# Result rows of a language-model layer: h1·(1 + r) − m·r by one ScalarE activation in place of a GpSimd addition

## The chip, the cores and the metric

The kernel runs on one core of a Trainium2 chip. The metric is the time of one execution in microseconds of that core; lower is better. Three runs of the kernel before are given.

## What is computed

For 8 sequences of 1024 tokens the reference looks up embeddings of width 512 (64 rows of the table are adapted first), and then runs one layer:

```
h  = embed(x)
h1 = h + attn(layernorm(h))          # a linear recurrence: 32 heads, 128 states each, then a gate and Wo
h2 = h1 + ffn(layernorm(h1))         # only for the 128 of 1024 tokens with the highest router logit
```

The code that is changed belongs to the last line. Of this kernel's names: `ffn` takes x2 = layernorm(h1) = (h1 − m)·r, with m the mean and r = 1/sqrt(var + eps) of each row, and adds its own input back in. So every result row is h1 + x2, and on the chosen 128 rows of a sequence the output of the two-layer network is added afterwards, by a scatter.

## The kernel before, in words

The order of work on every engine is written out by hand, and the engines meet only at semaphores. `passes` calls the body `one` for passes b = −2 to 9. Each pass has 32 steps (h = 0 to 31), one for each head, and works on up to four sequences at once, each at another stage:

- pre, of sequence b + 1: embedding rows are gathered, normalized and multiplied with Wx and Wg, in eight tiles of 128 tokens.
- ssm, of sequence b: for each head ScalarE makes u (Exp L498, then Ln L507), its square (L449) and the decay (L455), VectorE runs the scan (L911), and TensorE seeds the next head (L632) and contracts the states (L643).
- post, of sequence b − 1, for eight tiles t = 0 to 7. This is the stage of the change. It is in passes 1 to 8.
- ffn, of sequence b − 2: the router's ranks (VectorE, steps 0 to 5), the gather of the 128 rows and 16 chunks of weights (SyncE loads them at L280 and L284, TensorE uses them at L749 and L756).

Pass 1 has pre, ssm and post; passes 2 to 6 have all four; pass 7 has no pre; pass 8 has post and ffn only; pass 9 has ffn only. Passes 2 to 6 take some 200 us each.

A tile t of post goes like this, with step(t) = 6 + 3t:

- SyncE loads q_xd (the skip rows, L321) and q_gate (L322) at step(t) − 3 and q_h (the rows h, L326) at step(t) − 1. GpSimd makes q_gate at step(t) − 2 (L409, L413).
- TensorE transposes q_gate (L684) at step(t), ScalarE copies the high part (L525), VectorE subtracts the low part (L962), and TensorE multiplies with Wo (L613) at step(t) + 1.
- VectorE adds ps_b to q_h at step(t) + 2 (L1005), which gives h1 in q_h, and takes mean and variance (L1007, L1009). ScalarE makes r in rstd2 (L581, L583) at step(t) + 3.
- VectorE makes x2 at step(t) + 4 (L1014) and the router logit from it (L1020). x2 and q_h have two buffers each, by t % 2.
- GpSimd adds x2 to q_h at step(t) + 5 (L417). It works through its own queue in order: in the same step lies nothing else of post, but L409 and L413 of tile t + 2 are ahead of it, and in passes with pre also L399 (the skip rows).
- SyncE stores x2 (L331) and q_h (L333) at step(t) + 5. The load of q_h of tile t + 2 (L326) waits for these stores to land, and whatever stands behind it in SyncE's queue waits too: the loads of q_xd and of the weights.

For tile 7, step(t) + 4 and step(t) + 5 would be 31 and 32; both are cut to 31, so x2, the logit and the addition of tile 7 stand in the last step of the pass. Behind that step `close` follows: ScalarE copies db_raw (L462) and makes the last square and decay, VectorE runs scan 30, the low parts of db (L918, L919), the router's one_hot (L923) and scan 31.

In the profile x2 is written x, as buffer numbers are left out, and the scan's tile is called states.

Of the kernel before, what the change touches and what calls it, by code (L numbers as in the profile page):

```python
# [11 lines left out]
P = 128  # L12
# [49 lines left out]
def post_step(t):  # L62

    return 6 + 3 * t
# [12 lines left out]
def build(nc, ids, W, delta_t, train_row, train_col, Wx, Wg, bg, Wo, A_t, Dp, Wr, br, W1, b1_t, W2, b2, out):  # L77
# [7 lines left out]
    with ctx:  # L85
# [48 lines left out]
        q_gate, q_xd, q_h = sb("q_gate", [P, 2, DM]), sb("q_xd", [P, 1, DM]), sb("q_h", [P, 2, DM])  # L134
        yt_hi, yt_lo = sb("yt_hi", [P, KC, P], F32R), sb("yt_lo", [P, KC, P], F32R)
        x2 = sb("x2", [P, 2, DM])
        stats2, mv2, rstd2 = sb("stats2", [P, 2, 6]), sb("mv2", [P, 2, 2]), sb("rstd2", [P, 2])

        logit = sb("logit", [P, TILES])
# [48 lines left out]
        s_ql, s_qx = [sem("post_load_even"), sem("post_load_odd")], sem("post_load_xg")  # L188
        s_ym, s_yf, s_qt, s_yth, s_ytl = sem("y_gated"), sem("y_full"), sem("post_t"), sem("yt_hi_ready"), sem("yt_lo_ready")
        s_wo, s_h1, s_st2, s_mv2, s_ln2, s_rs2 = sem("wo_done"), sem("h1_ready"), sem("stats2_ready"), sem("mv2_ready"), sem("lnv2_ready"), sem("rstd2_ready")  # L190
        s_x2, s_lg, s_base = sem("x2_ready"), sem("logit_ready"), sem("base_ready")
        s_store = [sem("store_even"), sem("store_odd")]

        s_dg, s_lb, s_lr = sem("diag_ready"), sem("logit_bcast"), sem("logit_row_ready")
# [146 lines left out]
        def _(pool):  # L341
# [35 lines left out]
            def one(b, pre=False, ssm=False, before=False, post=False, ffn=False):  # L377
                for h in range(H):
# [21 lines left out]
                    if post:  # L400
                        for t in range(TILES):
                            n = TILES * (b - 1) + t
                            half = 4 * (b - 1) + t // 2
                            if h == post_step(t) - 2:

                                wait(pool, s_qx, 16 * (n + 1))
                                wait(pool, s_yr, 2 * GROUPS * b - 1 + t // 4)
                                g = q_xd[:, 0, :].rearrange("p (h d) -> p h d", d=HD)
                                pool.tensor_tensor(g, g, y[:, (b - 1) % 2, t, :].unsqueeze(2).broadcast_to([P, H, HD]),  # L409
                                                   ALU.add).then_inc(s_ym, 1)  # L410
                                wait(pool, s_ql[t % 2], 16 * (half + 1))
                                wait(pool, s_ym, n + 1)
                                pool.tensor_tensor(q_gate[:, t % 2, :], q_gate[:, t % 2, :], q_xd[:, 0, :],  # L413
                                                   ALU.mult).then_inc(s_yf, 1)
                            if h == min(post_step(t) + 5, H - 1):
                                wait(pool, s_x2, n + 1)
                                pool.tensor_tensor(q_h[:, t % 2, :], q_h[:, t % 2, :], x2[:, t % 2, :], ALU.add).then_inc(s_base, 1)  # L417
                    if ffn and h == FX_STEP:

                        wait(pool, s_ix, b - 1)  # L420
# [18 lines left out]
        def _(act):  # L439
# [27 lines left out]
            def one(b, pre=False, ssm=False, before=False, post=False, ffn=False, careful=False):  # L467

                for h in range(H):
# [105 lines left out]
                    if post:  # L575
                        for t in range(TILES):
                            n = TILES * (b - 1) + t
                            if h == post_step(t) + 3:
                                wait(act, s_mv2, n + 1)
                                q = t % 2  # L580
                                act.activation(rstd2[:, q:q + 1], mv2[:, q, 1:2], ACT.Ln, bias=eps_c).then_inc(s_ln2, 1)  # L581
                                wait(act, s_ln2, n + 1)
                                act.activation(rstd2[:, q:q + 1], rstd2[:, q:q + 1], ACT.Exp, scale=-0.5).then_inc(s_rs2, 1)  # L583
                    if ffn:
                        if h == FX_STEP + 1:
                            wait(act, s_ft, b - 1)
                            act.activation(fxt[:, :, :].rearrange("p k n -> p (k n)"), ps_f[:, :], ACT.Copy).then_inc(s_fxt, 1)
                        if h == chunk_step(HALF) - 1:
                            wait(act, s_hc, HALF // 2 * (b - 1))
                            act.activation(hid[:, :, :], hid[:, :, :], ACT.Gelu).then_inc(s_gelu, 1)  # L590
                            act.preload_act_table_set(NATURAL_LOG_EXP)
# [171 lines left out]
        def _(dve):  # L763
# [164 lines left out]
            def one(b, pre=False, ssm=False, before=False, post=False, ffn=False, careful=False):  # L928
# [17 lines left out]
                for h in range(H):  # L946
# [51 lines left out]
                    if post:  # L998
                        for t in range(TILES):
# [10 lines left out]
                            if h == min(post_step(t) + 4, H - 1):  # L1010
                                wait(dve, s_rs2, n + 1)
                                wait(dve, s_store[q], 32 * (4 * (b - 1) + t // 2))
                                wait(dve, s_base, n - 1)
                                dve.tensor_scalar(x2[:, q, :], q_h[:, q, :], mv2[:, q, 0:1], rstd2[:, q:q + 1],  # L1014
                                                  ALU.subtract, ALU.mult).then_inc(s_x2, 1)
                                wait(dve, s_x2, n + 1)
                                if t == 0:
                                    wait(dve, s_sl, b - 1)
                                wait(dve, s_lg, n)
                                dve.tensor_tensor_reduce(out=one_hot[:, 0:4, :].rearrange("p t c -> p (t c)"), in0=x2[:, q, :], in1=wr_row[:, :], scale=1.0,  # L1020
                                                         scalar=br_c, op0=ALU.mult, op1=ALU.add,
                                                         accum_out=logit[:, t:t + 1]).then_inc(s_lg, 1)
# [66 lines left out]
```

## Time and profile before

| | us |
|---|---|
| median of three runs | 1809.03 (1808.13 to 1810.55) |
| the profiled execution | 1816.09 |
| its span, first to last instruction | 1814.3 |
| mean granted clock of TensorE | 0.849 of full speed |
| busy: PE, DVE, ACT, POOL | 1336.1, 1423.4, 1351.1, 604.2 |
| chain that ended last: DVE, ACT, PE, issue | 30%, 26%, 21%, 19% |

PE is TensorE, DVE is VectorE, ACT is ScalarE, POOL is GpSimd, SP is SyncE. Busy time is summed over the whole span; what bounds the kernel changes several times within a pass, so the stretches have to be read one by one.

### The profile page before, as it was taken

The numbers are of one execution on the slowest core, as the hardware profiler recorded it, in microseconds if no ns is written. First come the engines' busy times: TensorE is split into PE (matmuls) and PEld (weight loads), VectorE is DVE, ScalarE is ACT, GpSimd is POOL, SyncE is SP. The second block draws the span as 40 slices with busy tenths as digits, with TensorE's granted clock in tenths as the row PEclk, the third lists the DMA queues.
The fourth block names the chain that finished last, engine by engine and source line by source line (L and its number), as shares of the span: only waits on it lengthen the run. The fifth ranks groups of instructions, "written<-read, shape, count | busy, mean of one in ns | idle before, by whom it ended". The sixth has DMA issues, their size and how long they took to land.

```text
span 1814.3 us, 26071 instructions
## 1 busy us (share of the span) xinstructions
PE 1336.1 (74%) x9282; PEld 931.6 (51%) x9282; DVE 1423.4 (78%) x1958; ACT 1351.1 (74%) x1985; POOL 604.2 (33%) x427
## 2 busy tenths in 40 slices
PE   1867758776698669885898669885999557837635
PEld 1645536553576347653675347643775246426332
DVE  6447779998997998888897888888897889873340
ACT  0479999997699869996799859995899859912101
POOL 3332115543343434433334333433352213222200
PEclk9988869987899869996899769996999678959858
DMA  3332113333265524553265424553365215425614
GB/s 118 128 94 70 47 49 120 124 117 106 66 202 152 163 71 151 169 175 108 77 189 167 159 70 138 171 163 111 102 201 164 88 37 165 154 85 181 203 48 127
DMA packets 140681, 228.09 MB, mean 126 GB/s; under 512 B 18244, under 2 KB 51524, under 8 KB 140520
## 3 DMA queue, kind: packets, MB, share of 16 engines
q1 hardware_dynamic: 128436, 205.02, 35.0%
q0 software_dynamic: 12080, 21.15, 4.5%
q8 instruction: 74, 1.21, 0.3%
q14 instruction: 91, 0.71, 0.1%
HBM read 156.74 MB, written 86.11 MB: 134 GB/s over the span
## 4 chain that ended last, share of the span: by engine, by line
DVE 30%; ACT 26%; PE 21%; issue 19%; DMA 2%; POOL 1%; DVEq 0%; ACTq 0%; SPq 0%; POOLq 0%
DVE states L911 10%; ACT decay L455 6%; ACT u L498 6%; ACT u L507 5%; PE ps_t L613 4%; PE ps_b L613 3%; PE ps_p L613 3%; DVE one_hot L869 3%; DVE one_hot L866 2%; PE ps_f L756 2%; PE ps_z L632 2%; DVE picked L936 2%; DVE one_hot L872 2%; PE ps_y L643 2%; ACT xt_hi L518 1%
## 5 line engine op out<-in xcount | busy, mean ns | idle before, releaser
L911 DVE TENSOR_TENSOR_SCAN states<-decay,states 128x1024 f32<-128x1024 f32 x256 | 616.6, 2408 | 29.3 <-ACT decay L455 29.3
L498 ACT ACTIVATE u<-ps_z 128x1024 f32<-128x1024 f32 x256 | 260.2, 1016 | 48.5 <-PE ps_z L632 45.0
L455 ACT ACTIVATE decay<-u,a_t 128x1024 f32<-128x1024 f32 x256 | 293.2, 1145 | 0.0
L632 PE MATMUL ps_z<-db_parts,head_sel 64*128 64x512 f32 x512 | 147.8, 573 | 181.4 <-ACT u L498 147.6
L409 POOL TENSOR_TENSOR q_xd<-q_xd,y 128x512 f32<-128x512 f32 x64 | 104.8, 1637 | 503.1 <-DMA q_xd<-skip 418.7
L507 ACT ACTIVATE u<-u 128x1024 f32<-128x1024 f32 x256 | 270.1, 1055 | 0.3
L449 ACT ACTIVATE states<-u 128x1024 f32<-128x1024 f32 x256 | 270.1, 1055 | 0.0
L643 PE MATMUL ps_y<-states,c_now 128*32 128x128 f32 x4096 | 162.9, 308 | 57.0 <-DVE picked L936 43.9
L632 PEld LDWEIGHTS ps_z<-db_parts,head_sel 64*128 64x128 f32 x512 | 54.3, 209 | 270.4 <-ACT u L498 190.0
L399 POOL TENSOR_TENSOR xn<-xn,dp_row 128x512 f32<-128x512 f32 x64 | 98.3, 1536 | 233.4 <-PE ps_x L662 232.9
L643 PEld LDWEIGHTS ps_y<-states,c_now 128*32 128x32 f32 x4096 | 122.4, 123 | 102.1 <-issue 77.4
L756 PE MATMUL ps_f<-ffn_w,hid 128*128 128x512 f32 x256 | 128.9, 628 | 18.4 <-DMA ffn_w<-W 13.7
L749 PE MATMUL ps_f<-fxt,ffn_w 128*128 128x128 f32 x1024 | 134.3, 287 | 7.5 <-ACT hid L554 3.5
L417 POOL TENSOR_TENSOR q_h<-q_h,x 128x512 f32<-128x512 f32 x64 | 91.1, 1423 | 144.1 <-DVE x L1014 144.0
L749 PEld LDWEIGHTS ps_f<-fxt,ffn_w 128*128 128x128 f32 x1024 | 128.1, 201 | 17.2 <-issue 7.5
L955 DVE TENSOR_TENSOR xt_lo<-ps_x,xt_hi 128x512 fp32r<-128x512 f32 x64 | 44.1, 689 | 116.7 <-ACT xt_hi L518 116.5
L413 POOL TENSOR_TENSOR q_gate<-q_gate,q_xd 128x512 f32<-128x512 f32 x64 | 113.4, 1772 | 19.2 <-DMA q_gate<-gates 11.8
L613 PE MATMUL ps_t<-wg_hi,xt_hi 128*128 128x512 f32 x256 | 116.8, 456 | 0.0
L373 POOL DMA_INDIRECT emb<-adapted,row_i x64 | 83.6, 1306 | 99.6 <-DMA emb<-W,id_i 87.7
L613 PE MATMUL ps_b<-wo_hi,yt_hi 128*128 128x512 f32 x256 | 111.5, 435 | 2.0 <-DVE yt_lo L962 2.0
L613 PE MATMUL ps_t<-wg_hi,xt_lo 128*128 128x512 f32 x256 | 108.6, 424 | 0.0
L613 PE MATMUL ps_t<-wg_lo,xt_hi 128*128 128x512 f32 x256 | 106.9, 418 | 0.0
(167 smaller groups left out, 2816.7 us busy)
## 6 DMA issues: line engine op xcount, KB each, us to landing
ffn_w<-W SPq DMA_DIRECT2D x128, 512.0 KB, 4.3
embedded<-emb SPq DMA_DIRECT2D x64, 256.0 KB, 3.5
skip<-xn SPq DMA_DIRECT2D x64, 256.0 KB, 2.7
gates<-gate SPq DMA_DIRECT2D x64, 256.0 KB, 4.2
q_xd<-skip SPq DMA_DIRECT2D x64, 256.0 KB, 3.6
q_gate<-gates SPq DMA_DIRECT2D x64, 256.0 KB, 4.5
q_h<-embedded SPq DMA_DIRECT2D x64, 256.0 KB, 2.8
normed<-x SPq DMA_DIRECT2D x64, 256.0 KB, 4.4
```

What stands on the lines that cost most here:

```text
L409: pool.tensor_tensor(g, g, y[:, (b - 1) % 2, t, :].unsqueeze(2).broadcast_to([P, H, HD]), ALU.add).then_inc(s_ym, 1)
L413: pool.tensor_tensor(q_gate[:, t % 2, :], q_gate[:, t % 2, :], q_xd[:, 0, :], ALU.mult).then_inc(s_yf, 1)
L449: act.activation(x[:, h // GROUP % 2, h % GROUP, :], u[:, h % USLOTS, :], ACT.Square).then_inc(s_xa, 1)
L455: act.activation(a[:, h % ASLOTS, :], u[:, h % USLOTS, :], ACT.Exp, scale=a_t[:, h:h + 1]).then_inc(s_a, 1)
L498: act.activation(now, z, ACT.Exp).then_inc(s_zr, 1)
L507: act.activation(now, now, ACT.Ln, bias=1.0).then_inc(s_d, 1)
L613: last = pe.matmul(psum, lhs[:, k, :], rhs[:, k, :], start=(k == 0 and j == 0), stop=(k == KC - 1 and j == 2 and not more))
L632: pe.matmul(ps_z[:, half, :], head_sel[low:low + 2 * H, h:h + 1].broadcast_to([2 * H, P]), db_parts[low:low + 2 * H, :], start=False, stop ...
L643: last = pe.matmul(ps_y[BLK * q:BLK * q + BLK, P * j:P * j + P], cs[:, c % 2, BLK * k:BLK * k + BLK], x[:, g % 2, :, BLK * k:BLK * k + BLK ...
L749: last = pe.matmul(ps_f[:, col:col + P], w[:, k, P * f:P * f + P], fxt[:, k, :], start=(k == 0), stop=(k == KC - 1))
L756: last = pe.matmul(ps_f[:, :], hid[:, f, :], w[:, j, :], start=(f == 0), stop=(f == FT - 1))
L911: dve.tensor_tensor_scan(s, a[:, h % ASLOTS, :], s, 0.0, ALU.mult, ALU.add).then_inc(s_scan, 1)
```

## The change

GpSimd's addition is taken out. VectorE writes two numbers for each row into a new tile `res`, right behind x2: 1 + r, and −m·r. ScalarE computes q_h·(1 + r) − m·r in place, at the end of the post part of step(t) + 5. In ScalarE's queue this is behind the step's heads and, in steps 11, 14, 17 and 20, behind the copies of hid (L554). SyncE's code is the same, and the semaphore that its store of q_h waits for is now raised by ScalarE.

```diff
+        res = sb("res", [P, 2, 2])
...
-                            if h == min(post_step(t) + 5, H - 1):
-                                wait(pool, s_x2, n + 1)
-                                pool.tensor_tensor(q_h[:, t % 2, :], q_h[:, t % 2, :], x2[:, t % 2, :], ALU.add).then_inc(s_base, 1)
...
+                    if post:
+                        for t in range(TILES):
+                            n = TILES * (b - 1) + t
+                            if h == min(post_step(t) + 5, H - 1):
+                                q = t % 2
+                                wait(act, s_x2, n + 1)
+                                wait(act, s_res, 2 * n + 2)
+                                act.activation(q_h[:, q, :], q_h[:, q, :], ACT.Identity, bias=res[:, q, 1:2],
+                                               scale=res[:, q, 0:1]).then_inc(s_base, 1)
                     if ffn:
...
                                 dve.tensor_scalar(x2[:, q, :], q_h[:, q, :], mv2[:, q, 0:1], rstd2[:, q:q + 1],
                                                   ALU.subtract, ALU.mult).then_inc(s_x2, 1)
+                                dve.tensor_scalar(res[:, q, 0:1], rstd2[:, q:q + 1], 1.0, None, ALU.add).then_inc(s_res, 1)
+                                dve.tensor_scalar(res[:, q, 1:2], mv2[:, q, 0:1], rstd2[:, q:q + 1], -1.0, ALU.mult, ALU.mult).then_inc(s_res, 1)
                                 wait(dve, s_x2, n + 1)
```

On GpSimd, in a pass with pre, the queue was this (L366 and L373 gather rows, L399 makes the skip rows, L409 and L413 make q_gate):

```order
L409 TENSOR_TENSOR q_xd<-q_xd,y 128x512
L413 TENSOR_TENSOR q_gate<-q_gate,q_xd 128x512
L373 DMA emb<-adapted,row_i 128x512 x2
L399 TENSOR_TENSOR xn<-xn,dp_row 128x512
L417 TENSOR_TENSOR q_h<-q_h,x 128x512
L409 TENSOR_TENSOR q_xd<-q_xd,y 128x512
```

The addition L417 stood behind three other pieces of work of its tile's neighbours. Now the queue has the same pieces without it:

```order
L410 TENSOR_TENSOR q_xd<-q_xd,y 128x512
L414 TENSOR_TENSOR q_gate<-q_gate,q_xd 128x512
L374 DMA emb<-adapted,row_i 128x512 x2
L400 TENSOR_TENSOR xn<-xn,dp_row 128x512
L410 TENSOR_TENSOR q_xd<-q_xd,y 128x512
```

On ScalarE the row now stands between the decay of one head (L453) and the Exp of the next (L496); here it is at the end of one step, and r of the next tile (L579, L581) follows a step later:

```order
L496 ACTIVATE u<-ps_z 128x1024
L447 ACTIVATE states<-u 128x1024
L505 ACTIVATE u<-u 128x1024
L453 ACTIVATE decay<-u,a_t 128x1024
L589 ACTIVATE q_h<-q_h,res 128x512
L496 ACTIVATE u<-ps_z 128x1024
L447 ACTIVATE states<-u 128x1024
L505 ACTIVATE u<-u 128x1024
L453 ACTIVATE decay<-u,a_t 128x1024
L579 ACTIVATE rstd<-mv,small 128x1
L581 ACTIVATE rstd<-rstd 128x1
```

So ScalarE does the row once in three steps, between two heads, and everything behind it in its queue moves back by it.

## Rows read from the trace of the kernel before

**Rows 1.** The page, part 1: busy us (share of the span) xinstructions of each engine.

```profile
PE 1336.1 (74%) x9282; PEld 931.6 (51%) x9282; DVE 1423.4 (78%) x1958; ACT 1351.1 (74%) x1985; POOL 604.2 (33%) x427
```

**Rows 2.** Busy by stretch: stretch, length, busy us of each engine, clock, DMA.

```profile
core 0: us, PE busy (x) PEld busy (x) DVE busy (x) ACT busy (x) POOL busy (x), PEclk, DMA share, GB/s
298.00:422.00 124.00, 96.58 (x748) 67.47 (x747) 122.72 (x132) 119.04 (x173) 55.69 (x32) 0.92 0.34 114
890.00:973.00 83.00, 75.66 (x600) 58.48 (x598) 70.52 (x82) 81.88 (x130) 33.33 (x21) 0.96 0.52 159
991.00:1029.00 38.00, 26.25 (x194) 14.17 (x192) 36.63 (x42) 31.36 (x42) 17.77 (x12) 0.88 0.48 152
1482.00:1591.00 109.00, 85.55 (x704) 59.29 (x702) 101.43 (x99) 105.41 (x137) 26.23 (x17) 0.88 0.44 140
```

**Rows 3.** Timeline of ACT: start, us, instruction, [idle before <- releaser].

```profile
318.50 0.29 ACT L563 ACTIVATE rstd<-mv,small 128x2 f32<-128x2 f32 x1 [1.13 <-DVE mv L984]
...
352.31 0.29 ACT L563 ACTIVATE rstd<-mv,small 128x2 f32<-128x2 f32 x1 [2.22 <-DVE mv L984]
...
422.38 0.29 ACT L563 ACTIVATE rstd<-mv,small 128x2 f32<-128x2 f32 x1 [1.29 <-DVE mv L984]
...
997.86 1.02 ACT L498 ACTIVATE u<-ps_z 128x1024 f32<-128x1024 f32 x1 [0.89 <-PE ps_z L632]
...
1021.53 0.29 ACT L563 ACTIVATE rstd<-mv,small 128x2 f32<-128x2 f32 x1 [1.85 <-DVE mv L984]
```

**Rows 4.** Lines L1020 and L417: times in ns min/median/max, first and last start.

```profile
L1020 DVE CUSTOM_DVE_ANT_0 one_hot<-x,wr_row,small x64: 750/752/3479, 311.1 to 1716.0; 128x512 f32<-128x512 f32 x64
...
L417 POOL TENSOR_TENSOR q_h<-q_h,x x64: 1257/1291/3287, 311.1 to 1716.1; 128x512 f32<-128x512 f32 x64
```

**Rows 5.** Timeline of POOL and DVE at the end of passes 2 and 4.

```profile
607.92 1.83 POOL L417 TENSOR_TENSOR q_h<-q_h,x 128x512 f32<-128x512 f32 x1 [1.03 <-DVE x L1014]
...
608.80 3.10 DVE L911 TENSOR_TENSOR_SCAN states<-decay,states 128x1024 f32<-128x1024 f32 x1
...
1022.05 1.27 POOL L417 TENSOR_TENSOR q_h<-q_h,x 128x512 f32<-128x512 f32 x1 [13.20 <-DVE x L1014]
...
1022.01 1.86 DVE L1020 CUSTOM_DVE_ANT_0 one_hot<-x,wr_row,small 128x512 f32<-128x512 f32 x1
...
1023.80 2.28 DVE L911 TENSOR_TENSOR_SCAN states<-decay,states 128x1024 f32<-128x1024 f32 x1
1026.11 0.68 DVE L918 TENSOR_TENSOR db_parts<-db_raw,db_parts 32x512 fp32r<-32x512 f32 x1
```

**Rows 6.** Groups by line: busy us, mean ns of one | idle before.

```profile
L455 ACT ACTIVATE decay<-u,a_t 128x1024 f32<-128x1024 f32 x256 | 293.2, 1145 | 0.0
L507 ACT ACTIVATE u<-u 128x1024 f32<-128x1024 f32 x256 | 270.1, 1055 | 0.3
L574 ACT ACTIVATE gate<-gate 128x512 f32<-128x512 f32 x64 | 40.4, 632 | 2.0
L858 DVE TENSOR_SCALAR small<-small 128x1 f32<-128x1 f32 x8 | 1.2, 154 | 0.3
```

**Rows 7.** Timeline of ACT near the end of pass 4.

```profile
1009.50 1.05 ACT L507 ACTIVATE u<-u 128x1024 f32<-128x1024 f32 x1
1010.44 1.14 ACT L455 ACTIVATE decay<-u,a_t 128x1024 f32<-128x1024 f32 x1
...
1022.08 0.63 ACT L462 ACTIVATE db_parts<-db_raw 128x512 fp32r<-128x512 f32 x1
```

**Rows 8.** The chain that ended last, in pass 8: start, us, what.

```profile
1697.52 1.07 POOL q_xd L409
...
1699.98 1.23 POOL q_h L417
...
1701.23 4.00 DMA out<-q_h
...
1705.65 5.77 DMA ffn_w<-W
```

**Rows 9.** Timeline of DVE and of SP in pass 8.

```profile
1692.01 0.54 DVE L1014 TENSOR_SCALAR x<-q_h,mv,rstd 128x512 f32<-128x512 f32 x1
...
1698.94 0.47 SPq L331 DMA_DIRECT2D normed<-x  x1
```

More of the change, by code:

```diff
@@ L190, in build @@
         s_wo, s_h1, s_st2, s_mv2, s_ln2, s_rs2 = sem("wo_done"), sem("h1_ready"), sem("stats2_ready"), sem("mv2_ready"), sem("lnv2_ready"), sem("rstd2_ready")
-        s_x2, s_lg, s_base = sem("x2_ready"), sem("logit_ready"), sem("base_ready")
+        s_x2, s_res, s_lg, s_base = sem("x2_ready"), sem("residual_scale"), sem("logit_ready"), sem("base_ready")
         s_store = [sem("store_even"), sem("store_odd")]
```

## The prediction

> **What bounds the kernel now.** I read the busy times first. GpSimd is busy for a third of the span, VectorE for 78% and ScalarE for 74% [rows 1]: the addition leaves an engine with room and goes to one with little, so the stretches decide. In [rows 2], take the middle passes (2 to 6, all alike; pass 4 stands for them). From 890 to 973, steps 8 to 21, ScalarE is busy for 81.9 of 83 us and VectorE for 70.5: ScalarE sets the pace. Tiles 0 to 3 of post fall here (steps 11, 14, 17, 20). A stretch follows in which TensorE has no gap, and then from 991 to 1029 VectorE is busy for 36.6 of 38 us and ScalarE for 31.4: VectorE sets the pace, and tiles 5 to 7 fall there. ScalarE's last wait of the pass is for VectorE, 1.85 us [rows 3], and it is the measure of how far it is ahead. In pass 1 (298 to 422) and pass 7 (1482 to 1591) both engines are nearly full. In pass 8 no heads are left, and the chain goes through loads, GpSimd and stores [rows 8].
>
> Then I looked at what the addition does to its neighbours. The logit L1020 takes 0.75 us in the median and up to 3.48 [rows 4]. It starts where L417 starts: at 1022.01 it took 1.86 us beside an L417 of 1.27 us, and at 608.80 a scan took 3.10 us, where 2.28 is usual, with the L417 of 607.92 running into its start [rows 5]. So an L417 that meets a VectorE instruction with two inputs in SBUF costs VectorE 0.8 to 1.1 us.
>
> **The part on ScalarE.** 64 activations are added, 128x512 from SBUF to SBUF, with a tile as scale and a tile as bias. L574, of the same shape with numbers, takes 0.632 us. A scale from a tile costs L455 against L507 1.145 − 1.055 = 0.09 us [rows 6]. Two back to back overlap: L507 starts at 1009.50, takes 1.05, and the next starts at 1010.44, 0.11 us before it ends [rows 7]. The low bound is one such surcharge or none: 0.632 − 0.10 = 0.53 us. The high bound is two and no overlap: 0.81 us. I take two, with overlap: 0.71 us, since both operands come from a tile. Here the rows show the surcharge for one operand only.
>
> The Trainium skill, page "ScalarE: Activation LUTs", section "What ACT_TABLE_LOAD costs", says that each pointer operand adds about 93 ns; with one surcharge instead of two the row would cost 0.62 us, and the sum below would be 2 us lower.
>
> In a middle pass tiles 0 to 3 pay in full: 4 × 0.71 = +2.8 us, as there is no gap to hide it in. Tiles 4 to 6 lie ahead of ScalarE's waits of 0.89 and 1.85 us [rows 3] and hide in them nearly. Without that cover they cost up to 2.1 us more. Tile 7 stands behind the 1.85 us wait and ahead of L462, which VectorE's L918 waits for. L462 starts at 1022.08 [rows 7]; x2 is done by 1022.01, so with 0.2 us for res, 0.8 for the row and 0.6 for L462 it is done at 1023.6, and L918 stands behind scan 30, which after the relief ends at 1025.0. Hidden, with 1.4 us to spare.
>
> **The part on VectorE.** 128 instructions of 128x1 are added. L858 takes 0.154 us [rows 6]; they are independent, and the logit waits for x2 to land anyway. Bounds for the pair: 0 and 0.31 us. I take 0.1 us, of which tiles 5 to 7 count: +0.3. Taken away is the collision of L417: tile 7's logit falls from 1.86 to 0.75 (−1.1), in all five passes; tile 6's L417 costs the scan 0.82 us in two passes and the logit 1.1 to 1.5 in three, 1.1 in the mean. Tiles 0 to 4 meet ScalarE's or TensorE's stretch, where relief for VectorE is worth nothing.
>
> **The sum.**
> - Passes 2 to 6: +2.8 − 1.1 − 1.1 + 0.3, and +0.2 for what tiles 4 to 6 don't hide: +1.1 each, +5.5.
> - Pass 1: VectorE's relief is 8.0 us over tiles 0 to 6 (four logits at 1.1, the longest at 3.48 − 0.75 = 2.7 [rows 4], a scan at 0.8), but ScalarE's waits for it are 1.13 + 2.22 + 1.29 = 4.6 us [rows 3], and seven rows cost it 5.0. It becomes the bound at +0.4. At the end, x2 (0.55) and the logit (1.86) of tile 7 then come to lie beside ScalarE's work: −2.4. Together −2.
> - Pass 7: ScalarE has 109.0 − 105.4 = 3.6 us of gaps [rows 2] for seven rows of 5.0: +1.4, less 1.1 for tile 7: 0, rounded.
> - Pass 8: L417 stood behind L409 and L413 of the tile after next. For tile 5, x2 is done at 1692.55 [rows 9], and yet L417 ran only at 1699.98, behind the L409 that waited for its load; the store left at 1701.23, and the last weights, behind it in SyncE's queue, at 1705.65 [rows 8]. ScalarE is idle there, so the row is ready when SyncE comes to this store, soon after 1698.94 [rows 9]: −1.8 at once and, where the store lands sooner under less traffic, −2.5. The cycles ahead of it give −1 at most, as the row of tiles 1 to 3 waits behind the copies of hid (and delays the Gelu by 0.7). The last logit gives −1. Together −4.5; the bounds are −1 (the last logit alone) and −8.8 (6 × 1.28 of L417, and 1.1).
>
> Sum: 5.5 − 2 + 0 − 4.5 = **−1.0 us**. The profiled execution of 1816.09 us (span 1814.3) would become 1815.1; the median of the runs shown is 7 us under it, and the same difference gives 1809.03 − 1.0 = **1808.0 us**.
>
> **SyncE and GpSimd.** SyncE's store of q_h waits for ScalarE now. In the middle passes the row comes at the end of step(t) + 5, mostly before the late L417 came; nothing waits for it closely. GpSimd's gathers come earlier at the pass's end, as they no longer stand behind an L417 that waited 13.2 us for x2 [rows 5]. Their takers stand behind the router in VectorE's queue, so I give nothing for it.
>
> **Rivals.**
> 1. VectorE binds more than I say. Then pass 1 gains its whole relief of 8.0 + 1.1 less 0.8 for res (−8.3 instead of −2), pass 7 likewise (seven logits, 7.6 less 0.8, −6.8 instead of 0), together 13 us more: 1795. For it: VectorE is busy for 122.7 of 124 us in pass 1. Against: ScalarE has only 5 us of gaps there. A drain at its bound of −8.8 also belongs here (1804).
> 2. ScalarE sets the pace to the end of the pass: slower. Tiles 4 to 6 want 3 × 0.71 = 2.1 us, and relief moves VectorE forward by 1.1 before ScalarE's last wait, 3.2 in all, against waits of 0.89 + 1.85 = 2.7 [rows 3]. If these waits can't be used, since they only mirror work that moves along, each middle pass costs 3.2 more: 5 × 3.2 = +16, less 0.2 × 5 counted above: 1823. It decides from the point where the wait of 1.85 us is gone. Against it: 31.4 busy of 38 us in that stretch.
> 3. The collisions stay. The remaining 192 additions and products of GpSimd slide into the place of L417, and VectorE keeps its stretches; the relief of 2.2 us in each middle pass is lost, while GpSimd's late L417 in pass 8 still goes: 1808 + 11 = 1819. Against: in the last step nothing else of that kind stands in GpSimd's queue.
>
> The Trainium skill, page "GPSIMD Engine Reference", section "Specifications", has GpSimd and VectorE share their SBUF interfaces and contend where VectorE's instruction has two inputs in SBUF or runs in a two-port mode, whatever GpSimd computes: by it the other additions and products collide as L417 did, which is what rival 3 needs, and the trace agrees for L417 [rows 5].
>
> **How the numbers follow.** About 0.2% (3.6 us) can be told from no change. The forecast has 0.52, with a range of its own of 1803 to 1813 (the price of 0.53 to 0.81 us is worth 20 × 0.18 = −3.6 and 20 × 0.10 = +2 us, the drain the rest); of it 0.12 lies below 1805.4 and 0.03 above 1812.6. Rival 1 has 0.24, and 0.23 of it is faster by over 0.2%. Rival 2 has 0.14, rival 3 has 0.04, both slower. That the places all hide and nothing moves has 0.06, same. So faster 0.35, slower 0.21, same 0.44. The range is 1796 to 1815: it takes in most of rival 1 and leaves out rivals 2 and 3 for the larger part.
>
> **What would show it.** Right: L1020 at 0.75 us in nearly all of 64; scans still stretched beside L399, L409 and L413; the new row at 0.80 to 0.82 us; ScalarE's stretch of 83 us in a middle pass longer by 2.8; its wait for L984 near 0 to 0.5 us at the pass's end; the store of tile 5 in pass 8 within 1 us of its x2 store. Wrong: a pass that is shorter by over 1 us (rival 1), one longer by over 3 us with that wait gone (rival 2), or logits that still take 1.86 us (rival 3).

## The result, and the profile after

The changed kernel takes 1817.29 us in the median of five runs (1814.0 to 1819.98), the kernel before beside it 1808.9 us (1806.59 to 1810.55, five runs). The ratio is 1.0049 with an interval of 1.0032 to 1.0065: slower by 0.5%, where −1.0 us was forecast, and 2.3 us above the upper end of the range. A second round of runs gave 1.0069 (1.0052 to 1.0086).

The profiled execution is 1817.29 us with a span of 1815.5, so it stands at the median. The one of before that the prediction read was 1816.09 us, 7 us above its own. Trace against trace the change costs 1.2 us; run against run it costs 8 to 12. That difference is half of this case. (Of two kernels run side by side the text gives the difference of their medians, or the ratio times the median beside it; the two differ by some 2 us.)

The changed kernel's page, busy time by engine and the chain of waits; to be held against [rows 1]:

```profile
PE 1334.4 (73%) x9282; PEld 930.0 (51%) x9282; DVE 1375.4 (76%) x2086; ACT 1395.0 (77%) x2049; POOL 484.0 (27%) x363
...
ACT 36%; PE 22%; DVE 21%; issue 17%; DMA 2%; ACTq 0%; POOL 0%; POOLq 0%; DVEq 0%; SPq 0%
```

GpSimd lost 120 us, VectorE 48 (though it has 22 us of new small work), and ScalarE gained 44. ScalarE now has the largest share of the chain, 36% where it was 26%. The new instructions and the old logit, one line or group at a time (ns min/median/max):

```profile
L589 ACT ACTIVATE q_h<-q_h,res x64: 798/808/842, 317.7 to 1719.1; 128x512 f32<-128x512 f32 x64
...
L1023 DVE TENSOR_SCALAR res<-rstd x64: 139/146/149, 310.6 to 1718.8; 128x1 f32<-128x1 f32 x64
...
L1024 DVE TENSOR_SCALAR res<-mv,rstd x64: 196/204/209, 310.7 to 1718.8; 128x1 f32<-128x1 f32 x64
...
L1029 DVE CUSTOM_DVE_ANT_0 one_hot<-x,wr_row,small x64: 732/743/1606, 310.8 to 1718.9; 128x512 f32<-128x512 f32 x64
```

The row takes 0.81 us by itself and 0.70 to 0.71 in a busy sequence: at the end of pass 4 below, the row of 1014.82 is followed by the next start at 1015.53. L574, the same shape with numbers as operands, took 0.632 us [rows 6], so two pointer operands cost 176 ns, 88 each. The Trainium skill, page "ScalarE: Activation LUTs", section "What ACT_TABLE_LOAD costs", says 93 ns for each; the trace agrees. The logit's worst case fell from 3479 ns [rows 4] to 1606. Fifteen of 64 are still stretched, beside GpSimd's L400, L410 and L414, and the mean of all is 0.94 us where it was 1.20.

The same four stretches as in [rows 2], now of the changed kernel:

```profile
core 0: us, PE busy (x) PEld busy (x) DVE busy (x) ACT busy (x) POOL busy (x), PEclk, DMA share, GB/s
298.00:422.00 124.00, 95.67 (x747) 67.28 (x746) 116.19 (x149) 123.14 (x179) 40.92 (x29) 0.92 0.35 118
890.00:973.00 83.00, 72.90 (x566) 57.29 (x564) 66.11 (x88) 81.65 (x131) 23.57 (x18) 0.96 0.52 159
991.00:1029.00 38.00, 27.86 (x204) 15.26 (x202) 36.02 (x51) 36.20 (x49) 14.23 (x9) 0.92 0.61 190
1482.00:1591.00 109.00, 88.25 (x702) 60.17 (x694) 94.01 (x112) 108.18 (x140) 19.27 (x12) 0.89 0.43 141
```

In pass 1 the bound has changed hands: ScalarE 123.1 of 124 us, VectorE 116.2, where it was 119.0 and 122.7. At the end of a middle pass ScalarE is busy for 36.2 of 38 us where it was 31.4. Its timeline there (start, us, instruction, idle before and by whom ended) shows the room used up: the wait for mv, 1.85 us in [rows 3], is 0.22:

```profile
1014.82 0.81 ACT L589 ACTIVATE q_h<-q_h,res 128x512 f32<-128x512 f32 x1
1015.53 1.01 ACT L496 ACTIVATE u<-ps_z 128x1024 f32<-128x1024 f32 x1
...
1023.95 0.29 ACT L561 ACTIVATE rstd<-mv,small 128x2 f32<-128x2 f32 x1 [0.22 <-DVE mv L991]
...
1024.67 0.81 ACT L589 ACTIVATE q_h<-q_h,res 128x512 f32<-128x512 f32 x1 [0.19 <-DVE res L1024]
1025.39 0.61 ACT L460 ACTIVATE db_parts<-db_raw 128x512 fp32r<-128x512 f32 x1
```

**A ruler for all kernels.** Each pass was cut at the starts of four instructions of ScalarE that every kernel has: the first Exp of the pass, the Exp of step 11, the Gelu (step 20), the Exp of step 31, and the next pass's first Exp. The table gives the sums over passes 2 to 6, as differences from the profiled execution of the kernel before in the second round of runs (label again_before, span 1804.5 us), and the rest of the span in the last column. "Late" counts those of passes 2 to 6 whose way from the first Exp to the copy of fxt (the 128 gathered rows of the ffn stage, transposed; step 8) is over 61.5 us. The profiled execution of again_before is no neutral zero either: at 1806.21 us it is 3.5 us under the median of its own runs (1809.71).

| kernel | to step 11 | to Gelu | to step 31 | pass's end | rest | late |
|---|---|---|---|---|---|---|
| again_before, us | 364.5 | 285.3 | 281.8 | 58.2 | 814.6 | 1 |
| before, as predicted from | +4.0 | −0.7 | +0.5 | +2.6 | +3.4 | 2 |
| changed kernel | +5.5 | +13.3 | +4.2 | −9.5 | −2.5 | 3 |
| again_after | +7.8 | +13.1 | +4.5 | −9.3 | −2.5 | 4 |
| early_rows | +0.2 | +13.4 | +2.2 | +1.1 | +3.9 | 1 |
| late_rows | +5.0 | −0.2 | +3.4 | −11.1 | −5.0 | 3 |
| act_extra | −2.5 | +13.3 | +5.6 | −1.8 | +6.3 | 0 |
| no_row | +4.6 | −0.9 | +2.3 | −9.1 | −4.9 | 3 |
| fill_before | +4.7 | −0.6 | −0.7 | +4.0 | +1.8 | 3 |
| fill_late | +8.5 | −0.8 | +3.0 | −8.4 | −2.2 | 5 |
| delay_short | +4.4 | −0.5 | −0.2 | +9.7 | +2.6 | 3 |
| delay_long | +5.4 | +0.1 | −0.9 | +19.3 | +3.9 | 3 |
| tiles67 | +7.6 | −0.9 | +3.1 | −5.7 | −5.4 | 4 |
| late_p1 | +4.7 | −0.7 | +2.9 | −10.3 | −4.0 | 3 |
| after_delay_short | +3.5 | +13.1 | +4.7 | −2.4 | +0.8 | 2 |
| after_delay_long | +8.0 | +13.3 | +4.0 | +5.0 | +0.9 | 4 |

Two columns obey the change: rows of tiles 0 to 3 on ScalarE cost 13.1 to 13.4 us before the Gelu, in every kernel that has them and in no other, and where the additions of tiles 4 to 7 are off GpSimd and nothing delays VectorE, the pass's end gives 8 to 11 back. The column up to step 31 does so in part. It has 3 to 4.6 us more with late rows on ScalarE and 5.6 in act_extra, but 2.3 us more in no_row too, which has no row anywhere, and 2.2 in early_rows; so what the late rows themselves cost there isn't told apart. The first column is another matter. All that the change puts between the first Exp and step 11 is tile 0's res, 0.35 us of VectorE in step 10, and yet this column moves by up to 8.5 us, and by 5.4 in kernels without res (delay_long).

### The profile page after: what moved, and what is told of

It is laid out like the page before. It is cut to its first block, busy times and chain, and to the rows that moved or that the text cites. A ratio compares the mean times of both kernels' runs of the same rounds, so it can differ in the third digit from the quotient of the medians.

```text
span 1815.5 us, 26263 instructions
## 1 busy us (share of the span) xinstructions
PE 1334.4 (73%) x9282; PEld 930.0 (51%) x9282; DVE 1375.4 (76%) x2086; ACT 1395.0 (77%) x2049; POOL 484.0 (27%) x363
## 4 chain that ended last, share of the span: by engine, by line
ACT 36%; PE 22%; DVE 21%; issue 17%; DMA 2%; ACTq 0%; POOL 0%; POOLq 0%; DVEq 0%; SPq 0%
ACT decay L453 8%; ACT u L505 8%; ACT u L496 8%; DVE states L918 6%; PE ps_t L620 4%; PE ps_p L620 3%; PE ps_b L620 3%; DVE one_hot L876 3%; PE ps_f L763 2%; DVE one_hot L873 2%; PE ps_z L639 2%; PE ps_y L650 2%; DVE one_hot L879 2%; ACT hid L552 2%; ACT xt_hi L516 1%
## 5 line engine op out<-in xcount | busy, mean ns | idle before, releaser
L918 DVE TENSOR_TENSOR_SCAN states<-decay,states 128x1024 f32<-128x1024 f32 x256 | 592.5, 2314 | 30.7 <-ACT decay L453 30.4
L453 ACT ACTIVATE decay<-u,a_t 128x1024 f32<-128x1024 f32 x256 | 293.1, 1145 | 0.0
L496 ACT ACTIVATE u<-ps_z 128x1024 f32<-128x1024 f32 x256 | 260.0, 1016 | 30.2 <-PE ps_z L639 23.7
L410 POOL TENSOR_TENSOR q_xd<-q_xd,y 128x512 f32<-128x512 f32 x64 | 89.4, 1396 | 636.1 <-DMA q_xd<-skip 537.7
L400 POOL TENSOR_TENSOR xn<-xn,dp_row 128x512 f32<-128x512 f32 x64 | 92.9, 1452 | 284.6 <-PE ps_x L669 284.4
L969 DVE TENSOR_TENSOR yt_lo<-ps_b,yt_hi 128x512 fp32r<-128x512 f32 x64 | 44.1, 690 | 119.3 <-ACT yt_hi L523 119.3
L374 POOL DMA_INDIRECT emb<-adapted,row_i x64 | 89.6, 1400 | 104.3 <-DMA emb<-W,id_i 92.4
L943 DVE TENSOR_TENSOR picked<-ps_y,diag 128x512 f32<-128x512 f32 x128 | 86.5, 676 | 25.4 <-PE ps_y L650 16.4
```

The costliest lines, as they stand in the source:

```text
L374: pool.indirect_dma_start(emb[:, t % 4, :], None, adapted_dram, bass.IndirectOffsetOnAxis(row_i[:, TILES * b + t:TILES * b + t + 1], 0), b ...
L400: pool.tensor_tensor(xn[:, t % 2, :], xn[:, t % 2, :], dp_row[:, :], ALU.mult).then_inc(s_xd, 1)
L453: act.activation(a[:, h % ASLOTS, :], u[:, h % USLOTS, :], ACT.Exp, scale=a_t[:, h:h + 1]).then_inc(s_a, 1)
L496: act.activation(now, z, ACT.Exp).then_inc(s_zr, 1)
L918: dve.tensor_tensor_scan(s, a[:, h % ASLOTS, :], s, 0.0, ALU.mult, ALU.add).then_inc(s_scan, 1)
```

## The experiments

The kernel before and the changed kernel once more, on one chip with the two halves of the change. No edit.

> The kernel before, unchanged. Its profiled execution of 1816.09 us stood 7 us above the median of its runs, and that of the changed kernel stood at its median. Theory A (the trace of before was an unusual one): a second trace comes out near 1809 us, and the missing 7 us lie in the stretch from the first Exp of a pass to the copy of fxt, where TensorE sets the pace (61.6 us in each pass on average before). Theory B (profiling costs 7 us): it is again near 1816. Its ratio to before is 1.000 within 0.002.

Measured: 1809.71 us, ratio 1.0016 (1.0005 to 1.0027). The profiled execution took 1806.21 us, so profiling doesn't cost 7 us, and the trace that the prediction read was an unusual one. Of the 9.9 us between the two traces the stretch that theory A named has 4.0.

> The changed kernel, unchanged. Ratio 1.0049 again within 0.002. By both theories steps 8 to 20 of a middle pass take 2.80 us more than before (four rows at 0.70) and the end of the pass gives 2 to 3.5 us back. Theory A: this trace shows where the other 7 us of the difference in the medians lie.

Measured: 1819.37 us, ratio 1.0069 (1.0052 to 1.0086).

**Half of the tiles each.** GpSimd keeps its addition where on_act(n) is false, with a semaphore for each engine:

```diff
+def on_act(n):
+    t, p = n % TILES, n // TILES + 1
+    return t >= 4        # early_rows: t < 4
...
-                            if h == min(post_step(t) + 5, H - 1):
+                            if h == min(post_step(t) + 5, H - 1) and on_act(n):
```

> Rows of tiles 4 to 7 by ScalarE, of tiles 0 to 3 by GpSimd as before. Theory 1 (the place decides: ScalarE pays only in steps 8 to 21, where it sets the pace, and VectorE is relieved at the end of a pass): each of passes 2 to 6 is 2 us shorter than before, pass 1 and 7 1 to 2 us, pass 8 about 2 us, so 10 to 16 us faster, ratio 0.991 to 0.995. Theory 2 (a row on ScalarE costs its 0.70 us wherever it stands, as ScalarE sets the pace to the end of the pass): 28 rows in passes 1 to 7, 20 us less a relief of 2.2 us in each of 7 passes, so +2 to +6 us, ratio 1.001 to 1.003.

Measured: 1800.83 us, ratio 0.9971 (0.9956 to 0.9985).

> Rows of tiles 0 to 3 by ScalarE, of tiles 4 to 7 by GpSimd as before. Theory 1: +2.8 us in each of passes 2 to 6 and nearly so in 7, little in pass 1, so 14 to 18 us slower, ratio 1.008 to 1.010, and the two halves add up to the whole change within 4 us. Theory 2: 28 rows of 0.70 less the relief of tiles 0 to 3 in passes 1 and 7 (up to 10 us), +10 us, ratio 1.005.

Measured: 1826.36 us, ratio 1.011 (1.0095 to 1.0125).

By the medians the late rows alone are 7 us faster than before, the early rows alone 19 us slower, and −6.9 + 18.7 = +11.8 is what the whole change cost beside them (+11.7); by the ratios it is −5.2 + 19.9 = +14.7 against +12.5. So the loss sits in tiles 0 to 3. By the table it is the +13.4 us before the Gelu, and the early rows get no relief for it. That is 20 rows at 0.70 less 0.9, because pass 2 of again_before itself took 57.8 us there and not the 56.9 of its other passes. The late rows gave less than the 10 to 16 us that theory 1 expected of them.

**The cost without the relief, and the relief without the cost.** act_extra adds to the kernel before, at the place of the row:

```diff
+                            if h == min(post_step(t) + 5, H - 1):
+                                wait(act, s_spare, n)
+                                act.activation(spare[:, :], wr_row[:, :], ACT.Identity, bias=ones[:, 0:1],
+                                               scale=ones[:, 1:2]).then_inc(s_spare, 1)
```

> The kernel before, GpSimd's addition kept, and beside it one activation 128x512 a tile on ScalarE at the place of the new row (pointer scale and bias, into a spare tile that nobody reads). It has ScalarE's cost without any relief. Theory (the cost on ScalarE is 4 rows x 0.70 us before Gelu in every pass with expert layer, +0.5 us from step 24 to 31, nothing given back at the pass's end): +3 to +4 us in each of passes 2 to 6, +1 to +2 in 1 and 7, total +16 to +23 us over before. Rival A (the rows hide where VectorE binds, only tiles 0 to 3 cost): +11 to +14 us. Rival B (ScalarE had room): under +6 us.

Measured: 1828.42 us, ratio 1.0107 (1.0081 to 1.0132), +19 us (+17 by the medians). Rival B is out by far, and A by a little: the interval begins at +14.7. The group of the new activation in its trace:

```profile
L591 ACT ACTIVATE spare<-wr_row,ones 128x512 f32<-128x512 f32 x64 | 52.0, 812 | 0.0
```

52 us of work on an engine with 450 us of idle time cost 17 to 19 us. In its trace these are 13.3 us before the Gelu, 5.6 up to step 31 and 6.3 outside passes 2 to 6, less 1.8 at the ends and 2.5 in the first column.

> The kernel before without the addition of x2 on any engine (the output rows hold h1, so the addition is left out): relief of VectorE and GpSimd without ScalarE's cost. Theory (each pass's end comes 2.5 us earlier, but TensorE's clock then rises later in the router's steps and takes up to 2.7 us back in most of passes 3 to 7; the drain gives little): -3 to -10 us against before, with 60.4 us from a pass's first Exp to the copy of fxt in some passes and 63 in others. Rival (the relief lasts, nothing takes it back): -15 to -20 us. Rival (the relief is worth what late_rows showed and no more): -7 us with all passes fast at 60.4 us.

no_row leaves the addition out, so its result rows hold h1 and not h1 + x2. The two waits for the addition, on SyncE and on VectorE, go with it:

```diff
-                                wait(pool, s_x2, n + 1)
-                                pool.tensor_tensor(q_h[:, t % 2, :], q_h[:, t % 2, :], x2[:, t % 2, :], ALU.add).then_inc(s_base, 1)
...
-                                wait(dve, s_base, n - 1)
```

Measured: 1792.03 us, ratio 0.99 (0.9876 to 0.9923), −18 us in the runs. That is the first rival's number, not the theory's. Its profiled execution is the slowest of its six runs, 6 us over the median, with a late rise in three passes and +4.6 us in the first column. So the relief is real and lasts in most runs. That the clock always takes it back, as I had thought after the first four runs, is wrong.

The cost alone (+17 to +19) and the relief alone (−18 to −19) add up to about nothing, and the change cost 8 to 12. They needn't add up, for where both engines are nearly full the slower one counts: pass 1 is 6.3 us shorter in no_row and 1.3 longer in act_extra, and 1.6 shorter in the changed kernel, not 5.0. The small work for res and the late rises lie in the remainder too; no run here has res without the row, so its price stays open.

**What the first column is.** Take pass 4 in the kernel before (again_before) and in the changed one. First Exp and copy of fxt, kernel before:

```profile
826.29 1.02 ACT L498 ACTIVATE u<-ps_z 128x1024 f32<-128x1024 f32 x1 [3.72 <-PE ps_z L632]
...
886.67 0.60 ACT L587 ACTIVATE fxt<-ps_f 128x512 f32<-128x512 f32 x1 [0.32 <-PE ps_f L735]
```

The changed kernel:

```profile
827.75 1.02 ACT L496 ACTIVATE u<-ps_z 128x1024 f32<-128x1024 f32 x1 [1.79 <-PE ps_z L639]
...
890.84 0.60 ACT L594 ACTIVATE fxt<-ps_f 128x512 f32<-128x512 f32 x1 [0.96 <-PE ps_f L742]
```

60.4 us and 63.1. In between TensorE waits for the router's weights, with 3.6 us of work in 12, and then has work without a gap. The rows of the windows view from 6 us after the first Exp, and from 30 on (the third number from the end is TensorE's granted clock), in the kernel before:

```profile
832.00:838.00 6.00, 5.41 (x46) 2.69 (x45) 2.84 (x3) 5.74 (x8) 2.67 (x3) 0.74 0.36 107
856.00:868.00 12.00, 3.58 (x14) 2.91 (x13) 11.44 (x31) 4.44 (x6) 4.98 (x5) 0.50 0.37 111
868.00:874.00 6.00, 6.00 (x61) 5.09 (x60) 5.96 (x19) 3.11 (x5) 0.27 (x1) 0.78 0.00 0
874.00:880.00 6.00, 6.00 (x35) 4.09 (x38) 4.08 (x4) 5.97 (x10) 5.52 (x6) 0.82 0.46 131
```

and in the changed kernel:

```profile
834.00:840.00 6.00, 5.95 (x44) 3.08 (x45) 3.39 (x3) 4.88 (x7) 1.27 (x1) 0.60 0.48 151
858.00:870.00 12.00, 3.37 (x12) 2.92 (x13) 11.47 (x30) 3.58 (x4) 4.60 (x5) 0.50 0.36 110
870.00:876.00 6.00, 6.00 (x46) 5.55 (x48) 5.86 (x18) 3.12 (x5) 0.29 (x1) 0.50 0.00 0
876.00:882.00 6.00, 6.00 (x35) 4.18 (x27) 4.10 (x4) 4.54 (x8) 3.10 (x5) 0.69 0.23 68
```

In both the granted clock is 0.50, the 1.2 GHz level, in the 12 us in which TensorE mostly waits. In the kernel before it is already raised within the next 6 us (0.78 in the mean); in the changed kernel those 6 us pass wholly at 0.50, and the mean after them is 0.69. TensorE is busy for all of these 6 us and sets the pace, so the difference is lost to the pass: 2.7 us. Pass 5 of the changed kernel has the early rise again and takes 60.7 us; pass 3 has the late one and 62.8. The passes fall into two groups, 59.9 to 61.1 us and 61.7 to 63.4, over all kernels together, and the kernel before has both.

What tells the groups apart can be read from the changes of the granted clock in the sixteen traces, five passes each. TensorE's work comes back 37.9 to 39.2 us after the first Exp in every one of the 80 passes. The rise that serves it comes 42.1 to 44.2 us after the first Exp in the 36 early passes and 50.5 to 52.6 us in the 44 late ones, and never in between. It goes with the first rise behind the first Exp: where this one came after 8.0 to 9.7 us, 26 of 29 passes were early, and where it came after 10.3 to 11.3 us, all 26 were late (the other 25 passes, with a first rise elsewhere, are mixed, 10 early and 15 late). So what a pass loses hangs on where it stands against the changes of the clock. In the five traces where GpSimd adds tiles 6 and 7, the delayed kernels left out, 7 of 25 passes are late; in the seven where it doesn't, 25 of 35. These passes aren't independent, as each starts where the one ahead of it ends.

**Could work keep the clock up?** Four more matmuls in step 4, where TensorE waits:

```diff
+                            wait(pe, s_lr, 2 * (b - 1))
+                            for k in range(4 if b <= B else 0):
+                                pe.matmul(ps_f[:, 8:DM], ident[:, :], wr_row[:, 8:DM], start=True, stop=True)
                             wait(pe, s_es, b - 1)
```

> The kernel before, with four more matmuls of 128x504 (into unused columns of ps_f, read by nobody) on TensorE in step 4 of each pass, where it stands 8 us without work and waits for the router's weights. Theory (what the steps after the router cost is set by how late TensorE's clock rises from 0.50 to 1.00): the clock rises earlier in every pass, from first Exp to copy of fxt falls from 60.4 us by 1 to 4 us, total -5 to -20 us. Rival (the clock follows and does not lead, TensorE is not what sets the pace there): 0 to +3 us, or +2 to +10 if the four matmuls at half clock outlast the wait and the chip answers by throttling later work.

Measured: 1815.63 us, ratio 1.0034 (1.0017 to 1.0052).

> late_rows (rows of tiles 4 to 7 on ScalarE, 0 to 3 on GpSimd) with the same four matmuls in step 4. Theory (late_rows won 2.5 us at each pass's end and lost up to 2.7 of it in three of four middle passes by the clock): with the clock risen in every pass nothing is taken back, so it is 12 to 16 us faster than fill_before, where late_rows was 7 us faster than before. Rival (the stretch is not set by the clock): fill_late minus fill_before is -7 us as without the matmuls.

Measured: 1803.49 us, ratio 0.9961 (0.9945 to 0.9977), 12 us below fill_before.

The first expectation fell. Pass 4 of fill_before, the same windows:

```profile
856.00:868.00 12.00, 7.76 (x20) 4.27 (x19) 11.44 (x28) 4.53 (x7) 4.93 (x5) 0.78 0.39 109
868.00:874.00 6.00, 6.00 (x36) 5.55 (x38) 5.96 (x21) 2.53 (x5) 0.00 (x0) 0.50 0.00 0
```

The matmuls did raise the clock, to 0.78 in the 12 us, but when the work that sets the pace arrived it was back at 0.50 and the rise was late again (three late passes of five). They filled only the first half of the wait. TensorE's timeline, the filling and the end of the wait:

```profile
856.24 4.74 PE L724 MATMUL ps_f<-wr_row,ident 128*128 128x504 f32 x8
865.22 0.54 PE L726 MATMUL ps_f<-weigh,ones 128*128 128x1 f32 x2 [4.24 <-DVE weigh L887]
```

So 4.7 us of work that ends 4.2 us ahead doesn't cure it; work up to the end of the wait wasn't tried. The 12 us between the two filled kernels would fit the theory's 12 to 16, but with the lever not working they are no evidence for it.

**Does the length of a pass decide?** One reduction more on VectorE at the end of passes 1 to 6, result unused:

```diff
+                if pre and post:
+                    dve.tensor_reduce(spare[:, 0:3], wr_row[:, :].unsqueeze(1).broadcast_to([P, 3, DM]),
+                                      axis=AX.X, op=ALU.max)      # long: 6
                 if pre:
                     wait(dve, s_dbh, b + 2)
```

> The kernel before with one reduction of 3x512 elements more on VectorE (about 1.75 us, result unused) ahead of db_parts at the end of passes 1 to 6, where VectorE sets the pace: it makes each pass longer and changes nothing else. If time simply adds up (rival): 6 x 1.7 = +10 us. Theory (whether TensorE's clock rises 43 or 51 us after a pass's first Exp, worth 2.6 us, hangs on where the pass begins against changes of the clock that the kernel doesn't set, so the length of a pass decides how often the late case comes): more than the delay itself, +12 to +16 us, with the late rise in three or more of passes 2 to 6.

Measured: 1824.67 us, ratio 1.0087 (1.007 to 1.0103), +15.7 us by the ratio.

> The same with 6x512 elements (about 3.35 us). If time simply adds up: +20 us, 10 us over delay_short. Theory: the late rise is about as rare as in the kernel before, so less than twice the first: +17 to +20 us, 3 to 7 us over delay_short, not 10.

Measured: 1825.04 us, ratio 1.0084 (1.0068 to 1.01), +15.2 us. The profiled execution is 9 us above this median, so it is not the typical one. Of its +19.3 in the table 16.6 are the delays of passes 2 to 6. It has three late rises where the theory expected few.

The groups of the delay, from the traces of delay_short and of delay_long:

```profile
L918 DVE TENSOR_REDUCE spare<-wr_row 128x3 f32<-128x1536 f32 x6 | 10.3, 1722 | 0.0
```

```profile
L918 DVE TENSOR_REDUCE spare<-wr_row 128x6 f32<-128x3072 f32 x6 | 19.9, 3321 | 0.0
```

10.3 us of delay cost 15.7, and 19.9 us cost 15.2 (by the medians alone 16.3 and 16.7; expected 17 to 20). Time that simply adds up is out: the second 9.6 us cost next to nothing, and by the ends of both intervals no more than 5.5. The same two delays on the changed kernel:

> The changed kernel with the delay of delay_short (one reduction of 3x512 elements, 1.72 us, at the end of passes 1 to 6). On the kernel before the short delay cost 15.8 us, 5.5 more than 6 x 1.72. Without the clock's effect a pass of the changed kernel is already some 1.7 us longer than before, about where delay_short stood, so theory: this delay brings it to where delay_long stood, the late rise becomes rarer, and it costs less than itself: +3 to +8 us over the changed kernel (+12 to +18 against before). Rival (time adds up here, what delay_short showed was something else): +10 to +11 over the changed kernel (+19 to +22 against before).

Measured: 1824.59 us, ratio 1.0073 (1.005 to 1.0095), +13.2 us against before.

> The changed kernel with the delay of delay_long (3.32 us). Theory: two short delays beyond, the late rise is common again, as in the changed kernel itself, so the delay costs about what it is: +17 to +22 us over the changed kernel (+26 to +32 against before), three or more late rises in passes 2 to 6. Rival (the changed kernel's clock cost is a fixed one, and every delay only adds): the same +20, but with the short one at +10.

Measured: 1836.63 us, ratio 1.0142 (1.0117 to 1.0167), +25.7 us against before.

The changed kernel stood at +8.9 and +12.5, so 10.3 us of delay cost it 0.7 to 4.3 (by the medians alone 3.9 to 7.1), and 19.9 us cost 13 to 17 (16 to 19 by the medians; 17 to 22 were expected). Where the kernel before pays for the short delay more than its length, the changed kernel pays less. In the traces the ends of passes 2 to 6 are 7 us longer with the short delay, less than its 8.6, and the first column is 2.0 and 4.3 us shorter than in the two traces of the changed kernel, with two late rises where they have three and four. The rival of a fixed cost to which each delay adds, +19 to +22 against before for the short one, is out. How much of the missing time is the clock's and how much was hidden in waits of VectorE isn't told apart.

**Which rows to move.** on_act with `t >= 6`, and with `t >= 4 or p == 1`:

> Rows of tiles 6 and 7 alone on ScalarE, 0 to 5 on GpSimd. Theory: what the last step of a pass gives (2.0 to 2.6 us) comes from these two tiles, and the +0.5 us of late_rows between steps 24 and 31 is the price of tile 6; so each pass end as in late_rows, and the total like late_rows, -5 to -9 us, or up to 2 us better where tiles 4 and 5 cost something. Rival (tiles 4 and 5 carry part of the relief): -2 to -5 us.

Measured: 1805.79 us, ratio 0.9983 (0.9968 to 0.9999), −3 us. That lies in the rival's range: tiles 4 and 5 carry part of the relief. The pass's end came 1.8 to 2.5 us earlier in three of the five middle passes, and in two not at all.

> late_rows with pass 1 wholly on ScalarE (there no expert layer stands beside it). Theory (pass 1 gained 1.3 us between steps 11 and 21 with all rows on ScalarE and nothing with the late ones alone): 1 us below late_rows, -7 to -10 us against before. Rival: same as late_rows, or 2 us above it where pass 1's earlier end only moves the clock's rise.

Measured: 1798.52 us, ratio 0.9942 (0.9924 to 0.996), −10 us. This version beats both kernels, and the changed one by 1% across rounds. In the traces pass 1 is 0.8 us shorter than in late_rows; that the runs differ by 5 us, in two sets of runs, isn't explained by it.

## Why the prediction was wrong

By its own steps, us; measured by the ruler as changed kernel less before, against the trace that the prediction read and against again_before:

| step | predicted | against [rows 1 to 9]'s trace | against again_before |
|---|---|---|---|
| rows of tiles 0 to 3, passes 2 to 6 | +14 | +14.0 | +13.3 |
| relief and res at the end, passes 2 to 6 | −9.5 | −12.1 | −9.5 |
| Gelu to step 31: rows of tiles 4 to 6 not hidden | +1 | +3.7 | +4.2 |
| first Exp to step 11, passes 2 to 6 | none | +1.5 | +5.5 |
| pass 1 | −2 | −1.1 | −1.6 |
| pass 7 | 0 | −2.3 | −1.7 |
| pass 8 and the end | −4.5 | −2.1 | 0.0 |
| ahead of pass 1 | none | −0.4 | +0.8 |
| sum | −1.0 | +1.2 | +11.0 |

- **The price of a row** was right, 0.71 taken and 0.70 measured in sequence, and so was its place: in a middle pass the way from the Exp of step 11 to the Gelu is 2.8 us longer (59.7 us where it was 56.9). The relief of 1.9 us net at the pass's end came too.
- **"Tiles 4 to 6 hide nearly"** was a mis-sized term: 0.2 us a pass taken, 0.7 to 0.8 measured for the stretch. Part of it may not be the rows', as no_row has 0.5 a pass there without any. The waits of 0.89 and 1.85 us [rows 3] were one pass's in one execution. That the first, which ends with TensorE, moved along instead of shrinking is a guess that no run tested.
- **The drain, −4.5,** failed in size: −2.1 measured against the trace that I read, and 0.0 against again_before. Here the trace misled. The last weights were issued 6.7 us after x2's store [rows 8, 9], and I took 2.5 off. The mechanism came: the store of tile 5 follows x2's store at once. SyncE in the changed kernel, x2's store, its own store, the next load, the weights:

```profile
1705.16 0.47 SPq L332 DMA_DIRECT2D normed<-x  x1
1705.68 0.43 SPq L334 DMA_DIRECT2D out<-q_h  x1
1710.53 0.32 SPq L327 DMA_DIRECT2D q_h<-embedded  x1
1710.89 0.43 SPq L285 DMA_DIRECT2D ffn_w<-W  x1
```

 The weights leave 5.7 us after x2's store, 1.0 better. The store was earlier by 1.8 us, but the next load, which waits for it to land, came 4.9 us behind it instead of 4.1. The last logit gave 1.1, as said. Against that, the Gelu of this pass came 0.9 to 2.2 us later, counted from the pass's first yt_hi (47.7 and 48.7 us in the two traces of the changed kernel, 46.5 and 46.8 in the two of before); 0.7 was taken for it. And the wait itself was partly chance: the way from the last yt_hi to the router's one_hot of the diagonal (L923) took 15.8 us in the trace that I read, 12.9 in again_before and 11.8 now.
- **The missing term** is TensorE's clock behind the router: +5.5 and +7.8 us in two traces of the changed kernel against again_before, +1.5 and +3.8 against the trace that I read. In the sum it stood nowhere, nor in a rival, and no reason was given for leaving it out.
- **The step that failed most is the last one: "the same difference gives 1809.03 − 1.0".** The profiled execution lay 7 us above its median, and I let the difference carry over. It doesn't, because what such a trace has too much of isn't spread evenly. Of the 9.9 us that it has over again_before, 4.0 lie in the first column (two late rises instead of one), 2.6 in longer pass ends and 2.7 in passes 7 and 8: the very places where the change relieves or where it loses. Against that trace the forecast errs by 2.2 us, against the runs by 9.4. That it comes within 2.2 us of the trace is partly luck: the terms miss by up to 2.7 us each and cancel.

The rivals: rival 2 had the sign and a near number (1823) by another cause. Its wait of 1.85 us did go, but the pass's end still came 1.9 us earlier, not 3.2 later. Rival 3 is out, the relief came. Rival 1 is out as a forecast: pass 1 became 1.1 to 1.6 us shorter, not 8.3. But no_row (−18 us, pass 1 shorter by 6.3) is what it looks like when ScalarE pays nothing. The page "GPSIMD Engine Reference" of the Trainium skill, section "Specifications", was cited for rival 3: GpSimd's remaining operations do still stretch VectorE (fifteen logits), but none slid into L417's place at the end of a pass.

How much of the +8 to +12 us is the clock's? Without the first column, the changed kernel's two traces stand at +5.5 and +5.9 us against again_before and at −0.3 and 0.1 against the other. So by these four traces at least some 3 us are the clock's, and the rest of the change is worth +6 at most. A closer split would want many traces of each kernel, and stays open.

## What to carry to other kernels

Move an operation only where the engine that takes it has room in that stretch: here tiles 4 to 7, and all tiles of pass 1, which has no ffn stage, give −10 us, and tiles 0 to 3 alone give +19. Before a sum of small terms is made on one profiled execution, hold it against the median: what an unusual trace has too much of lies in particular places, and a difference worked out there doesn't carry over. And where TensorE's clock rises in the middle of the work that sets the pace, a change of 1 or 2 us in a pass can cost or give more than itself; test a delay of two lengths before an explanation by engines is believed.

## What the runs showed of the hardware

- The clock's rise behind the router comes early or late, 42.1 to 44.2 or 50.5 to 52.6 us after a pass's first Exp, and the way to the copy of fxt takes 60 or 63 us accordingly, though TensorE's work comes back at 37.9 to 39.2 us in all 80 passes. It goes with where the clock's first rise of the pass fell (8.0 to 9.7 us: early in 26 of 29; 10.3 to 11.3 us: late in 26 of 26). The length of a pass alone doesn't tell: passes 2 to 6 take 1004.5 us in act_extra and 1003.4 in the changed kernel, with no late rise and with three. I take it that the clock changes at times of its own, which the kernel doesn't set, and that the start and length of a pass decide where they meet it; the two pairs of delays fit this, but it is argued, not shown. The Trainium skill, page "TensorE: Matmul & The Clock Gate", Part 1, says that what watches TensorE's activity is free-running and "doesn't reset when your kernel starts". The traces fit that: kernels with the same work come in both groups, and of two delays the longer costs no more.
- Adding 19.9 us of delay to the kernel before costs as much as adding 10.3 (15.2 and 15.7 us, each with an interval of some 3 us to either side).
- Taking 64 additions from GpSimd shortened VectorE's logits by 16.5 us in sum (0.26 us each in the mean) and its scans by 23.3 (2406 to 2314 ns over 256, against again_before), with none of these instructions changed. again_after has 18.8 and 20.0 us, and no_row, where nothing was added to VectorE either, 20.1 and 16.5.
